# Longhorn scan: one pair of states read out by TensorE through turned states and diagonals, and the first pair's decay product shared between VectorE and GpSimd

## The edit

Pair 1 of each tile is no longer multiplied by the queries on GpSimd. TensorE transposes its two state tiles in 8 blocks of 128x128 into `feed`, ScalarE copies them to SBUF (`keep_turned`), and TensorE multiplies them with diagonal matrices of the queries, which GpSimd makes once for each chunk, and adds to `y` (`add_turned`). The decay product of pair 0 is made by VectorE in even tiles and by GpSimd in odd ones. The gated tile is written over `zg` and the tile `yg` goes away. Semaphore counts and waits follow; hunks that only do so are left out here.

```diff
-    POOL_A = PAIRS_N - 1
+    TURNED = 1
...
-        yg = s.sb("yg", [D, CH])
+        q_diag, st_turned = (s.sb(x, [D, 2, NCH, D]) for x in ("q_diag", "st_turned"))
...
+        by_dve = lambda n: n % (2 * PAIRS_N) == 0
+        dve_as = lambda n: n // (2 * PAIRS_N) + 1
+        pool_as = lambda n: n + 1 - dve_as(n)
+        product = lambda n: n // PAIRS_N * (PAIRS_N - 1) + n % PAIRS_N - (n % PAIRS_N > TURNED)
...
+            if n % PAIRS_N == TURNED + 1:
+                feeds += 2
+                turn_at[n // PAIRS_N] = feeds
...
+                def make_diagonals(c):
+                    pool.wait_ge(qq_loaded[TURNED], 32 * (c + 1))
+                    if c:
+                        pool.wait_ge(S["turned_added"], c * NT)
+                    for j in range(2):
+                        i_ = nc.gpsimd.tensor_tensor(q_diag[:, j], qq[:, 2 * TURNED + j, :].rearrange("p (x t) -> p x t", t=D),
+                                                     ident[:].unsqueeze(1).broadcast_to([D, NCH, D]), ALU.mult)
+                    i_.then_inc(S["q_diag_ready"], 1)
...
                 make_a(1)
                 for n in range(N):
                     k, p = n // PAIRS_N, n % PAIRS_N
-                    if p != 2 and n + 2 < N:
+                    if n + 2 < N and not by_dve(n + 2):
                         make_a(n + 2)
-                    pool.wait_ge(S["st_ready"], 2 * n + 2)
-                    if k % NT == 0:
-                        pool.wait_ge(qq_loaded[p], 32 * (k // NT + 1))
-                    if n >= QS:
-                        pool.wait_ge(S["y_ready"], n - QS + 1)
-                    nc.gpsimd.tensor_tensor(qs[n % QS][:], st[n % ST][:], qq[:, 2 * p:2 * p + 2, :],
-                                            ALU.mult).then_inc(S["qs_ready"], 1)
+                    if p != TURNED:
+                        multiply(n)
+                    elif k % NT == 0:
+                        make_diagonals(k // NT)
...
-                    nc.tensor.matmul(red_ps[:], w_red[:, i, :], yg[:], start=(i == 0),
+                    nc.tensor.matmul(red_ps[:], w_red[:, i, :], zg[k % 2][:], start=(i == 0),
                                      stop=(i == NT - 1)).then_inc(S["red_ready"], 1)
+
+                def turn_states(n):
+                    k = n // PAIRS_N
+                    for j in range(2):
+                        feed = turn_at[k] - 1 + j
+                        pe.wait_ge(S["st_ready"], 2 * n + j + 1)
+                        if feed > 2:
+                            pe.wait_ge(S["taken"], feed - 2)
+                        for x in range(NCH):
+                            mm = nc.tensor.transpose(feed_ps[:, feed % 2, x * D:x * D + D], st[n % ST][:, j, x * D:x * D + D], ident[:])
+                        mm.then_inc(S["fed"], 1)
+
+                def add_turned(k):
+                    pe.wait_ge(S["q_diag_ready"], k // NT + 1)
+                    for j in range(2):
+                        pe.wait_ge(S["taken"], turn_at[k] - 1 + j)
+                        for x in range(NCH):
+                            mm = nc.tensor.matmul(y_ps[:, x * D:x * D + D], st_turned[:, j, x, :], q_diag[:, j, x, :], start=False,
+                                                  stop=False, skip_group_check=True)
+                    mm.then_inc(S["turned_added"], 1)
 
                 def read_out(n):
                     k, p = n // PAIRS_N, n % PAIRS_N
@@ -2471,12 +2518,18 @@
                     if p == 0:
                         if k:
                             reduce_tile(k - 1)
-                        nc.tensor.matmul(y_ps[:], d_diag[:, i, :], xc[:, i, c * CH:c * CH + CH], start=True, stop=False)
-                    pe.wait_ge(S["qs_ready"], n + 1)
+                        nc.tensor.matmul(y_ps[:], d_diag[:, i, :], xc[:, i, c * CH:c * CH + CH], start=True, stop=False,
+                                         skip_group_check=True)
+                    if p == TURNED:
+                        turn_states(n)
+                        return
+                    pe.wait_ge(S["qs_ready"], product(n) + 1)
                     for j in range(2):
-                        mm = nc.tensor.matmul(y_ps[:], ident[:], qs[n % QS][:, j, :], start=False,
-                                              stop=(p == PAIRS_N - 1 and j == 1))
+                        mm = nc.tensor.matmul(y_ps[:], ident[:], qs[product(n) % QS][:, j, :], start=False,
+                                              stop=(p == PAIRS_N - 1 and j == 1), skip_group_check=True)
                     mm.then_inc(S["y_ready"], 1)
+                    if p == TURNED + 1:
+                        add_turned(k)
...
+                def keep_turned(k):
+                    if k:
+                        act.wait_ge(S["turned_added"], k)
+                    for j in range(2):
+                        act.wait_ge(S["fed"], turn_at[k] - 1 + j)
+                        nc.scalar.activation(flat(st_turned[:, j]), feed_ps[:, (turn_at[k] - 1 + j) % 2, :],
+                                             ACT.Copy).then_inc(S["taken"], 1)
...
                     for row in refills(n):
                         take_row(*row)
+                    if p == TURNED + 1:
+                        keep_turned(k)
                     if n + 1 < N and p == PAIRS_N - 1:
                         add_one(n + 1)
...
-                        dve.wait_ge(S["qs_ready"], n - ST + 1)
+                        if (n - ST) % PAIRS_N == TURNED:
+                            dve.wait_ge(S["fed"], turn_at[(n - ST) // PAIRS_N])
+                        else:
+                            dve.wait_ge(S["qs_ready"], product(n - ST) + 1)
                         dve.wait_ge(S["carry_ready"], n - ST + 1)
                     V.tensor_tensor_scan(st[n % ST][:, j, :], a_[p][:, j, :], b_ps[:, j, :],
                                          carry[:, k % NT, 2 * p + j:2 * p + j + 1], ALU.mult,
                                          ALU.add).then_inc(S["st_ready"], 1)
 
                 def gate_tile(k):
-                    dve.wait_ge(S["y_ready"], PAIRS_N * (k + 1))
+                    dve.wait_ge(S["y_ready"], (PAIRS_N - 1) * (k + 1))
                     dve.wait_ge(S["taken"], z_at[k])
-                    if k:
-                        dve.wait_ge(S["red_ready"], k)
-                    V.tensor_tensor(yg[:], y_ps[:], zg[k % 2][:], ALU.mult).then_inc(S["yg_ready"], 1)
+                    V.tensor_tensor(zg[k % 2][:], y_ps[:], zg[k % 2][:], ALU.mult).then_inc(S["yg_ready"], 1)
 
                 make_a(0)
                 make_dx(0)
@@ -2632,7 +2695,8 @@
                     make_b(n, 0)
                     make_b(n, 1)
                     if p == PAIRS_N - 1 and k + 1 < TILES:
-                        make_a(n + 1)
+                        if by_dve(n + 1):
+                            make_a(n + 1)
                         make_dx(k + 1)
                     scan(n, 0)
                     scan(n, 1)
```

More of the change, by code:

```diff
@@ L2371, in longhorn_scan @@
             "zero_carry fed taken dt_ready sig_ready gate_ready dx_ready dve_a_ready pool_a_ready "
-            "a1_ready b_ready st_ready carry_ready qs_ready y_ready yg_ready red_ready red_stored").split()}
+            "a1_ready b_ready st_ready carry_ready qs_ready q_diag_ready y_ready turned_added yg_ready red_ready red_stored").split()}
         flat = lambda ap: ap.rearrange("p a b -> p (a b)")
@@ L2382, in refills @@
             return out
-        row_at, z_at, feeds = {}, {}, 0
+        by_dve = lambda n: n % (2 * PAIRS_N) == 0
+        dve_as = lambda n: n // (2 * PAIRS_N) + 1
+        pool_as = lambda n: n + 1 - dve_as(n)
+        product = lambda n: n // PAIRS_N * (PAIRS_N - 1) + n % PAIRS_N - (n % PAIRS_N > TURNED)
+        row_at, z_at, turn_at, feeds = {}, {}, {}, 0
         for p in range(PAIRS_N):
@@ L2409, in _ @@
                         fetch_keys(sp, broadcast, c, p)
-                        sp.wait_ge(S["qs_ready"], n + 1)
+                        if p == TURNED:
+                            sp.wait_ge(S["q_diag_ready"], c)
+                        else:
+                            sp.wait_ge(S["qs_ready"], product(n) + 1)
                         fetch_queries(sp, broadcast, c, p)
@@ L2426, in make_a, with multiply @@
                                             ALU.mult).then_inc(S["pool_a_ready"], 1)
+                def make_diagonals(c):
[6 more added lines that the diff above has]
+                    i_.then_inc(S["q_diag_ready"], 1)
+                def multiply(n):
+                    k, p, m = n // PAIRS_N, n % PAIRS_N, product(n)
+                    pool.wait_ge(S["st_ready"], 2 * n + 2)
+                    if k % NT == 0:
+                        pool.wait_ge(qq_loaded[p], 32 * (k // NT + 1))
+                    if m >= QS:
+                        pool.wait_ge(S["y_ready"], m - QS + 1)
+                    nc.gpsimd.tensor_tensor(qs[m % QS][:], st[n % ST][:], qq[:, 2 * p:2 * p + 2, :],
```

(14 more changed lines are left out.)

## The computation

```python
def step(S, inp):
    x_t, dt_t, k_t, q_t = inp
    d = sigmoid(dt_t + dt_b)
    k2 = k_t * k_t
    d = d / (1.0 + d * sum(k2, -1, keepdims=True))
    S = S * (1.0 - d[:, :, None] * k2[:, None, :]) + (d * x_t)[:, :, None] * k_t[:, None, :]
    y_t = einsum('bdn,bn->bd', S, q_t) + Dp * x_t
    return (S, y_t)
...
y = y * silu(z)
h_red = y @ reduce_w.T
```

## The kernel as it stood

| what | value |
|---|---|
| time, median of 3 runs | 1566.35 us (1565.74 to 1566.68) |
| profiled execution, its span | 1565.22 us, 1563.4 us |
| busy over the span: PE, DVE, ACT, POOL | 73%, 84%, 43%, 57% |
| busy from 320 to 360 us (inside the scan): PE, DVE, ACT, POOL | 32.43, 40.00, 18.58, 38.28 us of 40 |
| granted TensorE clock in that stretch | 0.83 of full speed |
| GpSimd, product with the queries (L2438), mean | 2357 ns, x96 |
| GpSimd, decay product (L2425), mean | 2351 ns, x72 |
| ScalarE, add one to a pair's decay (L2531), mean | 1057 ns |
| ScalarE, copy of 128x512 out of `feed` (L2516), mean | 592 ns |
| VectorE idle before the scans, in total | 7.3 us |

### Its profile

The page is one execution under the profiler, slowest core; times in us unless marked ns, Lnnn a source line. Parts: engine busy times, 40 slices in busy tenths (PEclk is TensorE's granted clock), DMA queues, the critical chain, the costliest instruction groups (busy, mean ns, idle before and its releaser), DMA issues. The chain is left out here.

```text
span 1563.4 us, 30596 instructions
## 1 busy us (share of the span) xinstructions
PE 1136.9 (73%) x6868; PEld 711.3 (45%) x6868; DVE 1311.1 (84%) x6998; ACT 674.7 (43%) x1834; POOL 894.5 (57%) x1520
## 2 busy tenths in 40 slices
PE   4679895587787768788777777777777777455553
PEld 2134332233233323335677667676777665233221
DVE  5645566999999999955888888888888886999996
ACT  3522395545455454414333333333333334454531
POOL 1000021999999999943656566665656563354555
PEclk9879997979888887998555555555555556676655
DMA  3035324205012040046000000000000000000000
GB/s 99 8 100 180 96 62 82 40 0 108 0 40 69 1 108 1 0 105 93 3 7 0 7 0 7 0 7 0 7 7 0 7 0 8 2 5 6 6 6 8
DMA packets 89289, 50.01 MB, mean 32 GB/s; under 512 B 58686, under 2 KB 74544, under 8 KB 89008
## 3 DMA queue, kind: packets, MB, share of 16 engines
q1 hardware_dynamic: 89224, 49.35, 13.9%
HBM read 44.61 MB, written 4.46 MB: 31 GB/s over the span
## 5 line engine op out<-in xcount | busy, mean ns | idle before, releaser
L2617 DVE TENSOR_TENSOR_SCAN ls_st<-ls_a,ls_carry,ls_b_ps 128x512 f32<-128x512 f32 x192 | 234.8, 1266 | 7.3 <-ACT ls_a L2531 7.3
L2438 POOL TENSOR_TENSOR ls_qs<-ls_st,l1s_qq 128x1024 f32<-128x1024 f32 x96 | 225.2, 2357 | 18.5 <-PE ls_y_ps L2477 13.9
L2477 PE MATMUL ls_y_ps<-ls_qs,top_ident 128*128 128x512 f32 x384 | 187.3, 636 | 9.2 <-POOL ls_qs L2438 9.2
L1967 ACT ACTIVATE tc_wb<-tc_state_ps 128x34 f32<-128x34 f32 x257 | 51.4, 200 | 323.7 <-PE tc_state_ps L1955 323.0
L2531 ACT ACTIVATE ls_a<-ls_a 128x1024 f32<-128x1024 f32 x96 | 101.1, 1057 | 171.8 <-POOL ls_a L2425 128.3
L2425 POOL TENSOR_TENSOR ls_a<-ls_sig,ls_nk 128x1024 f32<-128x1024 f32 x72 | 169.3, 2351 | 5.8 <-ACT ls_nk L2516 5.8
L1955 PE MATMUL tc_state_ps<-l1t_grad,l1t_up 128*64 128x17 f32 x1024 | 164.2, 268 | 0.0
L1955 PEld LDWEIGHTS tc_state_ps<-l1t_grad,l1t_up 128*64 128x64 f32 x1024 | 153.6, 227 | 0.0
L1943 PE MATMUL tc_p_ps<-tc_wb,l1t_ab 128*64 128x17 f32 x512 | 93.3, 263 | 75.5 <-DVE tc_wb L2043 72.9
L1803 POOL COPY l1t_raw<-l1t_kT 128x32 f32 (+1 forms) x65 | 13.8, 212 | 215.7 <-PE tc_state_ps L1955 215.7
L2477 PEld LDWEIGHTS ls_y_ps<-ls_qs,top_ident 128*128 128x128 f32 x384 | 81.2, 214 | 121.2 <-issue 102.4
(11 more groups left out here) (435 smaller groups left out, 3452.0 us busy)
## 6 DMA issues: line engine op xcount, KB each, us to landing
moe_share<-comb_scratch SPq DMA_DIRECT2D x64, 128.0 KB, 2.8
l1s_kk<-k_scratch SPq DMA_DIRECT2D x32, 256.0 KB, 7.4
l1s_qq<-q_scratch SPq DMA_DIRECT2D x32, 256.0 KB, 8.1
l_moe_w<-in_moe_w SPq DMA_DIRECT2D x34, 192.0 KB, 2.5
turned_scratch<-l1t_token SPq DMA_DIRECT2D x8, 256.0 KB, 3.7
l1t_rows<-turned_scratch SPq DMA_DIRECT2D x8, 256.0 KB, 5.3
emb_ids_i<-in_ids SPq DMA_DIRECT2D x1, 1024.0 KB, 4.9
l1t_raw<-in_cos SPq DMA_DIRECT2D x4, 256.0 KB, 3.6
```

Source lines behind the costliest of these rows:

```text
L2438: nc.gpsimd.tensor_tensor(qs[n % QS][:], st[n % ST][:], qq[:, 2 * p:2 * p + 2, :], ALU.mult).then_inc(S["qs_ready"], 1)
L2477: mm = nc.tensor.matmul(y_ps[:], ident[:], qs[n % QS][:, j, :], start=False, stop=(p == PAIRS_N - 1 and j == 1))
L2617: V.tensor_tensor_scan(st[n % ST][:, j, :], a_[p][:, j, :], b_ps[:, j, :], carry[:, k % NT, 2 * p + j:2 * p + j + 1], ALU.mult, ALU.add).t ...
```

## Measured

The edit cost 3.3% of the run time.

The kernel takes 1618.89 us (median of 4 runs, 1616.56 to 1621.36) against 1566.51 us before in the same comparison: 52.4 us slower, ratio 1.0334 with a 95% interval of 1.0321 to 1.0347. The profiled execution's span grew from 1563.4 to 1617.3 us.

The account below looks back on a forecast made before the run. VectorE was taken to bound the scan, its 14.6 us saving lost in waits for a new chain: 24 x (0.5 x 0.3 + 0.5 x 3.1), about 40 us, less some hidden, gives 36 us slower: 1602 us, range 1572 to 1628.

Parts of the forecast that it names:

- VectorE bounds the scan: Inside the scan, VectorE sets the time: 40.00 of 40 us busy in the table, with GpSimd just behind.
- At most 14.6 us are saved: In the scan, VectorE loses pair 0's decay product, 1.22 us, in 12 tiles: at most 14.6 us.
- The new chain to the next scan: From gating to next pair-0 scan: about 6.7 us at full clock, 9.5 us at lower; +0.3 or +3.1 us per tile.
- How many tiles run at the lower clock: In the scan's 24 tiles: two thirds started at the lower clock before, about half after; about 40 us lost in all.
- Some of it hides at chunk changes: In the waits at chunk changes: part of the about 40 us lost hides, leaving 36 us.

## Review

### Why the prediction was right in its cause and short in its size

The forecast was a kernel that is 36 us slower, in a range from 6 to 62 us; 52.4 us were measured.

**The main cause, shown.** The kernel became 52.4 us slower because TensorE's transposes of the states of pair 1 were put behind the reduction of the previous tile in TensorE's order, and ScalarE's copies of them ahead of the addition of one for the next tile. With the transposes moved ahead of the reduction, and their copies with them, the same work took 1553.0 us instead of 1618.89, and VectorE's idle time before the scans fell from 67.4 to 3.8 us. With only ScalarE's copies moved behind the addition of one (in all but the three tiles that end a chunk with another to come), it took 1569.51 us, so 49.4 of the 65.9 us between the two orders came with the place of the copies alone.

**VectorE bounds the scan: right for the kernel before.** The forecast took VectorE for the engine that sets the time of the recurrence. It was busy in 392.9 of the 403.0 us from the first scan to the end of the last one before, but in only 382.3 of 452.3 us after. Where the wait was taken away, the time followed VectorE's work.

**At most 14.6 us are saved: right as a bound within the noise, and lost as forecast.** The 12 decay products that went to GpSimd took 14.6 us of work away from VectorE. With VectorE making all 24 again the changed kernel took 1618.72 us, the same time, since VectorE waits anyway; with the transposes ahead of the reduction it came out 14.9 us faster than before (12 to 18 us by the interval).

**The new chain to the next scan: right.** The forecast said that the next tile's scan of pair 0 would wait for reduction, read-out, transposes, copies and addition of one in this order, and would begin 6.7 us after the gating at full clock and 9.5 us at the lower one, against 6.4 us before. In the two tiles gated at 448 and 468 us the trace shows 9.35 us, where VectorE made the next decay product, and 8.13 us, where GpSimd did, with waits of 2.88 and 2.60 us. The Trainium skill, PSUM — Partial Sum Buffer, section "Engine vs sequencer instructions", calls the queues of ScalarE, VectorE and GpSimd strict FIFO and says that matmuls start and complete in program order. The trace agrees: in the first of these tiles ScalarE stood idle for 7.93 us before the copies, and the addition behind them began at 456.99 us, although VectorE had finished its decay product at 451.05 us.

**How many tiles run at the lower clock: this is the term that was mis-sized.** The forecast read from the mean of the reduction's passes that about two thirds of the tiles had started at the lower clock, took half of them for the changed kernel because TensorE would be used more fully, and so had 1.7 us per tile and 40 us in all. The second pass of a reduction took about 592 ns at the full 2.4 GHz and 1061 ns at 1.2 GHz; counted by it, the reductions of 18 of 24 tiles were slow before and of 22 of 24 after, and the mean of all passes rose from 1002 to 1082 ns. Ahead of those 22 TensorE had idled 4.17 to 5.90 us each, waiting for the gating; in total it idled 111.3 us there, against 91.4 us before.

From the reduction's start to the transposes it took 455.23 - 448.78 = 6.45 us and 473.48 - 468.25 = 5.23 us in the two tiles, where reduction, diagonal and pair 0 took 3.54 us in a tile at full clock before. Over all 22 gatings that a scan of pair 0 follows, the time from the gating's end to that scan summed to 149.5 us before and 198.5 us after: 49.0 us more, or 2.2 us each. The mean granted clock over the whole scan was 0.85 in both kernels, so slow passes were not new; new is that they stand on the path to the next scan. That VectorE's waits postponed the gating and so lengthened TensorE's idle time fits these figures, but no run isolates it.

The Trainium skill, TensorE: Matmul & The Clock Gate, section "HAM oscillation — how this bites in real kernels", describes such a pattern for a loop that waits on DMA: the wait in each round lets the clock fall, and each round starts slow. The trace agrees with that for waits on VectorE, with the 5.04 us of idle time ahead of each of the two slow reductions.

**Some of it hides at chunk changes: wrong.** The forecast took 4 us off for that. The timeline shows one of the three longest waits in a chunk's last tile:

```profile
485.77 0.67 DVE L2689 TENSOR_TENSOR ls_zg<-ls_y_ps,ls_zg 128x512 f32<-128x512 f32 x1
...
494.08 1.12 PE L2503 MATMUL ls_feed_ps<-top_ident,ls_st 128*128 128x128 f32 x8 [0.62 <-ACT ls_nk L2568]
...
495.94 1.08 ACT L2568 ACTIVATE ls_nk<-ls_feed_ps 128x512 f32<-128x512 f32 x2
...
498.00 2.45 DVE L2682 TENSOR_TENSOR_SCAN ls_st<-ls_a,ls_carry,ls_b_ps 128x512 f32<-128x512 f32 x2 [5.09 <-ACT ls_a L2583]
```

There the copies of the next chunk's rows (`ls_nk`) share `feed` and ScalarE's order with the turned states, and the chain becomes longer by them instead of hiding in them. At these three chunk changes VectorE had waited 1.80, 1.81 and 3.51 us before; after, it waited 5.08, 5.09 and 5.10 us, so 8.1 us were added there and nothing was hidden.

**The sum.** The part from the first scan to the end of the last one grew by 452.3 - 403.0 = 49.3 us. VectorE's idle time in it rose by 59.9 us, from 10.1 to 70.0, as its idle time before the scans did (67.4 - 7.3 = 60.1 us), and its busy time fell by 10.6 us. That is less than the 14.6 us of products, as busy time counts stretches in which two records overlap only once; how the 4 us between them arise was not followed further. Some 5 us more lie ahead of and behind this part in the profiled executions, where no code was changed; their cause stays open.

### What to carry to other kernels

When work is moved to an engine with idle time, ask where in that engine's order it will stand, and what waits behind it in the order of every engine that it passes through. Here the idle time lay just ahead of the gating, but the new work was queued behind it; putting the transposes, and their copies with them, into that gap turned 52 us lost into 15 us gained with the same instructions. A saving on the busiest engine counts only if nothing new makes that engine wait.

### What was not expected of the hardware

TensorE's clock moved with the order of the work. The mean granted clock over the scan was 0.85 before and after the change, 0.90 with ScalarE's copies moved behind the addition of one, and 0.91 with the transposes moved ahead of the reduction. With the copies moved, 49 us came back where 38 had been worked out from the rows, TensorE's idle time before the reductions fell from 111.3 to 85.2 us, and the mean of the reduction's passes fell from 1082 to 847 ns. This would fit a loop in which VectorE's wait lengthens TensorE's idle time, the next passes run at half speed, and VectorE waits longer. It is not shown: before the change TensorE idled 91.4 us there, little more than 85.2, and the mean was 1002 ns.

The ten runs with the copies moved spread over 8.5 us (1567.0 to 1575.54), while those of the kernel before beside them spread over 2.9 us; why is open, as only one of the ten has a trace. Transposes of 128x128 in float32 are cheap on TensorE: eight took 1.04 us, and the sixteen records of the eight matmuls with the diagonals took 1.95 us. Their length was not what cost, as the run with the transposes ahead of the reduction makes all of them in 1553.0 us.
